# Attention with chosen blocks plus a routed low-rank expert on eight cores: front, loads and fillers in another order

## Chip, cores and metric

The kernel runs on all 8 NeuronCores of one Trainium2 chip (trn2), four on each die. Each core computes 256 of the 2048 output rows. The metric is the device time of the slowest core in microseconds (us). The profile is of one execution, taken on its slowest core, here core 5.

## What is computed

The input x is 2048 tokens by 512. It is normalised over its width (layernorm), and to x are added an attention and a routed low-rank expert of the normalised tokens:

```
q, k, v = xn @ Wq.T, xn @ Wk.T, xn @ Wv.T            # 32 heads of 16
q, k = rope(q), rope(k)
gate = einsum(q, mean of k over chunks of 64 tokens)  # own chunk always, future chunks never
allowed = the 4 chunks with the largest gate, and causal
p = softmax(where(allowed, q @ k.T / 4, -1e30));  o = p @ v
o = o * rsqrt(mean(o*o) + 1e-6) * norm_weight * sigmoid(xn @ Wg1.T @ Wg2.T)
attention = o @ Wo.T
expert = the expert with the largest logit of xn @ Wr.T + br, times its softmax weight:
         ((xn @ A_e.T) @ B_e.T) / 64
out = x + attention + expert
```

## The kernel before

Every core holds all 2048 keys (in its own order, its own 256 queries first) and its 256 queries. The program has a front, which makes keys, values, queries, chunk means and the expert, and a loop over the 32 heads.

**Front.** Products are taken in single-precision parts: a weight or token tile is written as a high part (ScalarE, `weight_high` L1117, `token_high` L1113) and a low part (VectorE, `weight_low` L1378, `token_low` L1383), and a product is three matmuls, high x high, high x low, low x high, of 128x128 by 128x512. The mean over the width is taken off the weights instead of the tokens: `weight_mean` (L655) forms it on TensorE, `centre` (L1307, keys) and `centre_pair` (L1311, values) subtract it on VectorE. Ahead of it TensorE runs 16 filler products (`keep_busy`, L645). The tokens come in four blocks of 512 (n = 0 to 3). The projections are ten units: eight of keys (two halves g of 16 heads for each block, 24 matmuls each, L703) and two of queries (16 matmul records, L715). A unit u goes through `rotate` (VectorE, four products, L1400 to L1403), `rotation_sums` (GpSimd, L1705 and L1706), `high` (ScalarE, L1142), `residual` (L487), `middle` (L1147), `lowest` (L477), and `store_parts` (SyncE, L558), by which three bf16 parts go to memory. `key_sums` (L1409) sums the rotated keys by chunk. `spread` (L667) puts the inverse deviations into PSUM bank 1 and `fold` (L1342) multiplies them into the rotation tables. The values are 16 tiles of 12 matmuls (`v_tile`, L731), which ScalarE copies out (L1134) from three banks in turn; the last eight tiles stand between the small steps at the end of the front: `turn_means(g)` and `order_means(g)` (the chunk means of heads 16g to 16g+15, L863 and L870), `turn_logits`, `gate_factor` (L883), `first_gates` (L755). Then come the expert's first product (`expert`, L940, 24 matmuls in two parts), the transposes of its hidden rows (L947) and its second product (`expert_output`, L955, eight single fp32 matmuls), put between the first ten pieces of the loop.

**Loop.** In iteration h TensorE computes the scores of head h (`scores`, L840, three groups), the values of heads h and h-1 (L855), the five pieces of head h+2 from which VectorE takes row maxima (`piece`, L817 and L822; the maxima L1530), and small transposes. The keys of a head stand in one of four places (`RING`), so SyncE loads the stack of head h+4 (three DMAs, L546) once the scores of head h are done, and piece (h+4, 0) waits for it.

**What sets the order.** Every engine runs its list in the order in which it is written, with counting semaphores between them. All DMAs are issued by SyncE, one behind the other. The transfers that matter here are, in SyncE's order before: the expert's first weights `wa`, units 6 and 7, the means and queries of heads 0 to 15, the mask rows `krows`, the first stacks, `wb`, the stores of units 8 and 9, the means and queries of heads 16 to 31 (L582, L591, six DMAs each), and five late constants (`late`: `xq` L626, then `sel`, `means`, `onorm`, `wo`, L628). In the loop:

```
for h in range(NH - RING):
    sp.wait_ge(s2_done, NG * (h + 1))      # scores of head h are done
    load_stack(h + RING)
...
if h == HB - 1:                            # TensorE, at the end of iteration 3
    pe.wait_ge(ld_b, 16 * 4)               # sel, means, onorm and wo have landed
```

## Time and profile before

| what | value |
|---|---|
| timed runs, median (lowest to highest) | 317.33 us (314.51 to 319.31), 3 runs |
| profiled execution, its own time | 313.23 us |
| its span on core 5, first to last instruction | 311.1 us |
| spans of all cores | 307.3 to 311.1 us |
| TensorE, VectorE, ScalarE, GpSimd busy | 95%, 71%, 58%, 37% of the span |
| first product of the front | at 14.88 us |
| first piece of the loop, first scores | at 143.68 and 156.83 us |
| one head in the loop | about 4.36 us |

Read it so: until 143.68 us is the front, from 156.83 us the loop over heads, and between them the expert's second product with the first pieces. The profiled execution is below the lowest of the timed runs; differences are worked out against it.

### The profile page before, as it was taken

What the parts mean: (1) busy time and instruction counts of PE and PEld (TensorE: products, weight loads), DVE (VectorE), ACT (ScalarE), POOL (GpSimd) and SP (SyncE); (2) the same over time, 40 slices, a digit from 0 to 9 for tenths busy, and PEclk for the clock granted to TensorE, in tenths of its full rate; (3) what the DMA queues carried; (4) which work ended last, traced back from release to release, by engine and by line L of the source; (5) the groups of instructions that cost most, each with busy time, mean ns of one, the idle gap of its engine ahead of it and who ended that gap; (6) DMA issues with size and microseconds to landing.
All of it is one profiled execution on the core that took longest, in us unless ns stands there. A gap on an engine that the chain in (4) does not pass through costs nothing.

```text
span 311.1 us, 9407 instructions; the slowest of 8 cores (307.3 to 311.1 us)
## 1 busy us (share of the span) xinstructions
PE 294.1 (95%) x3868; PEld 212.3 (68%) x3868; DVE 222.2 (71%) x579; ACT 179.6 (58%) x260; POOL 113.8 (37%) x127
## 2 busy tenths in 40 slices
PE   8599899999998958999999999999999999999995
PEld 8276688888866745775366667667666766676674
DVE  0549979958665442565478988989899898876663
ACT  1412536064123235824168888888888888888860
POOL 0001579395477992720003244405040220403140
PEclk9869999999999997999999999999999999999999
DMA  5999990399011865999923324423432332232001
GB/s 133 247 274 262 271 302 8 87 313 330 14 54 49 208 193 94 227 226 194 241 73 103 89 72 103 103 68 92 105 90 74 97 102 79 83 103 55 3 2 67
DMA packets 28778, 41.14 MB, mean 132 GB/s; under 512 B 7600, under 2 KB 18608, under 8 KB 28096
## 3 DMA queue, kind: packets, MB, share of 16 engines
q1 hardware_dynamic: 28736, 40.54, 49.5%
q8 instruction: 31, 0.51, 0.7%
q14 instruction: 11, 0.09, 0.1%
HBM read 32.83 MB, written 7.70 MB: 130 GB/s over the span
## 4 chain that ended last, share of the span: by engine, by line
PE 59%; DVE 2%; POOL 2%; ACT 1%; issue 0%; DVEq 0%; POOLq 0%
PE ps L817 14%; PE ps L840 14%; PE ps L855 12%; PE ps L731 5%; PE ps L955 3%; PE ps L940 2%; PE ps L1042 2%; PE ps L800 2%; PE ps L791 1%; PE ps L844 1%; PE ps L755 1%; POOL arena L487 1%; PE ps L883 1%; POOL arena L1706 1%; PE ps L822 1%; ACT arena L1147 0%
## 5 line engine op out<-in xcount | busy, mean ns | idle before, releaser
L1530 DVE TENSOR_REDUCE arena<-ps 128x1 f32<-128x512 f32 x160 | 104.8, 688 | 24.5 <-PE ps L822 16.8
L1254 ACT ACTIVATE arena<-ps 128x1024 f32<-128x1024 f32 (+1 forms) x96 | 88.0, 918 | 15.1 <-PE ps L840 11.4
L817 PE MATMUL ps<-kstack,qstack 127*32 127x512 bf16 x640 | 73.7, 385 | 0.1
L855 PE MATMUL ps<-arena,vall 128*17 128x256 f32 (+3 forms) x1024 | 62.6, 306 | 0.0
L840 PE MATMUL ps<-qstack,kstack 128*32 128x256 bf16 (+4 forms) x896 | 52.5, 253 | 0.5 <-ACT qstack L1229 0.5
L1767 POOL TENSOR_TENSOR arena<-arena,pick_sb 128x10 f32<-128x10 f32 x32 | 6.5, 204 | 111.1 <-DVE arena L1530 110.6
L840 PEld LDWEIGHTS ps<-qstack,kstack 128*32 128x32 bf16 (+1 forms) x896 | 38.1, 97 | 13.2 <-ACT arena L1254 6.4
L855 PEld LDWEIGHTS ps<-arena,vall 128*17 128x17 f32 x1024 | 35.8, 97 | 5.9 <-issue 0.2
L817 PEld LDWEIGHTS ps<-kstack,qstack 127*32 127x32 bf16 x640 | 24.4, 94 | 21.0 <-DVE arena L1530 17.5
L1142 ACT CAST arena<-arena 128x1024 bf16<-128x1024 f32 (+1 forms) x10 | 9.6, 959 | 40.1 <-POOL arena L1706 40.1
L731 PE MATMUL ps<-wh,xh 128*128 128x512 f32 x64 | 26.6, 415 | 1.4 <-POOL wl L1688 0.8
L731 PE MATMUL ps<-wl,xh 128*128 128x512 f32 x64 | 25.7, 401 | 0.0
L731 PE MATMUL ps<-wh,xl 128*128 128x512 f32 x64 | 25.5, 398 | 0.0
L822 PE MATMUL ps<-tri_sb,idb 128*32 128x64 bf16 x256 | 25.4, 193 | 0.0
L703 PE MATMUL ps<-xh,wh 128*128 128x512 f32 x56 | 22.6, 404 | 1.0 <-DVE kstack L1403 1.0
L703 PE MATMUL ps<-xh,wl 128*128 128x512 f32 x56 | 21.8, 390 | 0.0
L703 PE MATMUL ps<-xl,wh 128*128 128x512 f32 x56 | 21.8, 390 | 0.0
L1409 DVE TENSOR_REDUCE ksum<-arena 128x16 f32<-128x1024 f32 x8 | 9.8, 1220 | 15.4 <-POOL arena L1706 15.4
L1229 ACT COPY qstack<-ps 32x512 bf16<-32x512 bf16 (+1 forms) x32 | 17.6, 552 | 5.4 <-PE ps L791 4.7
L477 POOL TENSOR_TENSOR arena<-arena 128x1024 bf16<-128x1024 f32 (+1 forms) x9 | 19.1, 2118 | 2.7 <-ACT arena L1147 2.3
L487 POOL TENSOR_TENSOR arena<-arena 128x1024 f32<-128x1024 f32 (+1 forms) x9 | 18.4, 2042 | 1.9 <-ACT arena L1142 1.4
L1705 POOL TENSOR_TENSOR arena<-kstack 128x512 f32<-128x512 f32 (+1 forms) x10 | 11.8, 1176 | 16.7 <-DVE kstack L1403 16.7
(183 smaller groups left out, 514.5 us busy)
## 6 DMA issues: line engine op xcount, KB each, us to landing
k_parts<-arena SPq DMA_DIRECT2D x16, 384.0 KB, 4.7
kstack<-k_parts SPq DMA_DIRECT2D x32, 192.0 KB, 3.3
kstack<-k_parts SPq DMA_DIRECT2D x32, 128.0 KB, 3.1
qstack<-x SPq DMA_DIRECT2D x3, 1024.0 KB, 11.6
arena<-rope SPq DMA_DIRECT2D x4, 512.0 KB, 12.0
qstack<-xt SPq DMA_DIRECT2D x2, 1024.0 KB, 10.0
kstack<-k_parts SPq DMA_DIRECT2D x32, 64.0 KB, 3.0
qstack<-q_parts SPq DMA_DIRECT2D x12, 128.0 KB, 4.4
```

Source lines behind the costliest of these rows:

```text
L477: ops.tensor_tensor(parts[:, v % 4, :, 2, 0:wd], rot[:, v % 4, :, 0:wd], parts[:, v % 4, :, 1, 0:wd], ALU.subtract).then_inc(lo_done, 1)
L487: ops.tensor_tensor(rot[:, v % 4, :, 0:wd], rot[:, v % 4, :, 0:wd], parts[:, v % 4, :, 0, 0:wd], ALU.subtract).then_inc(res_done, 1)
L703: mm = pe.matmul(pbank(u, half), a[:, 0, k, m * P:(m + 1) * P], b[:, n % 2, k, :], start=(k == 0 and a is wh and b is xh), stop=(k == KT - ...
L731: mm = pe.matmul(ps[:, V_BANKS[t % len(V_BANKS)], :], a[:, n % 2, k, at:at + P], b[:, 1, k, :], start=(k == 0 and a is xh and b is wh), st ...
L817: mm = pe.matmul(o, qstack[0:P - 1, h, q0:q0 + 32], kstack[0:P - 1, h % RING, key:key + BW], start=True, stop=(r > 0), tile_position=(0, at))
L822: mm = pe.matmul(o[:, 0:CH], idb[:, at:at + 32], tri_sb[:], start=False, stop=True, tile_position=(0, at))
L840: mm = pe.matmul(dst[r:r + wide, at:at + q1 - q0], kstack[:, h % RING, j * P + r:j * P + r + wide], qstack[:, h, q0:q1], start=True, stop= ...
L855: mm = pe.matmul(PV[32 * r:32 * r + VW, q0:q1], v4[:, h, j, :], prob[:, i % PROBS, at:at + q1 - q0], start=(j in PV_FIRST), stop=(j in PV_ ...
L1229: nc.scalar.copy(qstack[KR:P, h:heads[-1] + 1:2, :], MISCB[KR:P, 0:NQ * len(heads)].rearrange("p (h c) -> p h c", c=NQ)).then_inc(misc_rea ...
L1254: nc.scalar.activation(prob[:, i % PROBS, 0:WIDTH[g]], s2_pair(i)[:, 0:WIDTH[g]], ACT.Exp, scale=float(HD) ** -0.5).then_inc(exp_done, 1)
L1530: nc.vector.tensor_reduce(mxp[:, h % 2, n:n + 1], S1[i % 2], AX.X, ALU.max).then_inc(s1_read, 1)
L1705: nc.gpsimd.tensor_tensor(rot[:, u % 4, 0, 0:wd], pr[:, 0], pr[:, 1], ALU.subtract)
```

## The change

- **Start.** 8 filler products instead of 16. The key weights are centred and split quarter by quarter: VectorE centres quarter k+1, then forms the low parts of quarter k. ScalarE takes the first token tile ahead of the first weight tile.
- **Front.** The first query unit is now unit 6, ahead of the keys of block 3 (units 7 and 8). `spread` and `fold` come earlier, the values' banks follow a list, the per-unit semaphores are now one for each of four slots. On VectorE the first pair of value weights is centred earlier, `fold(0)` stands ahead of the low parts of block 1, and the query unit 6 gets its `residual` and `lowest` there instead of on GpSimd. `turn_means(1)` and `order_means(1)` move from behind tiles 9 and 10 to behind tiles 13 and 15; `rotation_sums(8)` on GpSimd moves ahead of `lowest(7)`.
- **Loads.** The queries of heads 0 to 15 are loaded ahead of unit 7's store and the means; `wa` comes behind them, with a semaphore of its own; `krows` behind the first stack. The means and queries of heads 16 to 31 and the late constants move into the loop, behind the stack loads of heads 4 to 7. TensorE waits for the constants at the end of iteration 5 instead of 3.
- **Expert.** Its second product is three split matmuls instead of one fp32 matmul; the splits of `wb` and of the hidden rows are new work on ScalarE, GpSimd and VectorE.

```diff
-V_BANKS = (0, 1, 6)
+V_BANKS = (0, 1, 6, 0, 6, 0, 1, 6, 0, 1, 6, 0, 1, 6, 0, 1)
+def v_reads_before(t):
+    return max((i + 1 for i in range(t) if V_BANKS[i] == V_BANKS[t]), default=0)
-WARM_UP = 16
-UNITS = [(1, g, n) for n in range(NB - 1) for g in range(2)] + [(1, 0, NB - 1), (0, 0, 0), (1, 1, NB - 1), (0, 1, 0)]
+WARM_UP = 8
+UNITS = [(1, g, n) for n in range(NB - 1) for g in range(2)] + [(0, 0, 0), (1, 0, NB - 1), (1, 1, NB - 1), (0, 1, 0)]
...
-FOLDS_BEFORE_V = (1, 2, 4, 4)
+FOLDS_BEFORE_V = (1, 3, 4, 4)
-MISC_USES = [("low rank", 0), ("km turned", 0), ("km ordered", 0), ("logits", 0), ("km turned", 1), ("km ordered", 1), ("gates", 0), ("gates", 1), ("masks", 0),
+MISC_USES = [("low rank", 0), ("km turned", 0), ("km ordered", 0), ("logits", 0), ("gates", 0), ("km turned", 1), ("gates", 1), ("km ordered", 1), ("masks", 0),
...
-        lo_done = sem("lo_done")
+        lo_done = [sem(f"lo_done_{i}") for i in range(4)]
...
-            for u in range(2, 6):
+            for u in (2, 3, 4, 6, 5):
...
-            sp.wait_ge(proj_done, NU)
-            sp.dma_start(wa_sb, wa).then_inc(ld_gate, 16)
-            store_parts(6)
-            store_means(0)
-            store_parts(7)
-            load_means(0)
             sp.wait_ge(ln_step, 3 * NB)
             load_queries(0)
+            store_parts(7)
+            store_means(0)
+            load_means(0)
+            sp.wait_ge(proj_done, NU)
+            sp.dma_start(wa_sb, wa).then_inc(ld_wa, 16)
             sp.wait_ge(rot_done, NU)
-            sp.dma_start(kstack[KR:P, :, :], krows.unsqueeze(1).broadcast_to((NCH, RING, S))).then_inc(ld_rows, 16)
             for s, n in slot_uses(1, 0):
                 sp.wait_ge(st_part[s], 32 * n)
             load_stack(0)
+            sp.dma_start(kstack[KR:P, :, :], krows.unsqueeze(1).broadcast_to((NCH, RING, S))).then_inc(ld_rows, 16)
             sp.wait_ge(st_part[2], 64)
             sp.wait_ge(st_part[3], 64)
             sp.dma_start(wb_sb, wb).then_inc(ld_wb, 16)
             load_stack(1)
-            store_means(1)
             store_parts(8)
             store_parts(9)
             load_stack(2)
             load_stack(3)
-            load_means(1)
-            sp.wait_ge(x_split, NB * KT)
-            load_queries(1)
-            for s in range(4):
-                sp.wait_ge(st_part[s], 32 * len(range(s, NU, 4)))
-            sp.wait_ge(misc_done, misc_at("km ordered", 1) + 1)
-            sp.wait_ge(b_init, 1)
-            sp.dma_start(xres, xqr).then_inc(ld_res, 16)
-            for dst, src in ((sel_sb, sel), (means_sb, means), (onorm_sb, onorm), (wo_sb, wo)):
-                sp.dma_start(dst, src).then_inc(ld_b, 16)
+            def late_constants():
+                for s in range(4):
+                    sp.wait_ge(st_part[s], 32 * len(range(s, NU, 4)))
+                sp.wait_ge(b_init, 1)
+                sp.dma_start(xres, xqr).then_inc(ld_res, 16)
+                for dst, src in ((sel_sb, sel), (means_sb, means), (onorm_sb, onorm), (wo_sb, wo)):
+                    sp.dma_start(dst, src).then_inc(ld_b, 16)
             for h in range(NH - RING):
                 sp.wait_ge(s2_done, NG * (h + 1))
                 load_stack(h + RING)
+                if h == 0:
+                    store_means(1)
+                if h == 1:
+                    load_means(1)
+                if h == 2:
+                    sp.wait_ge(x_split, NB * KT)
+                    load_queries(1)
+                if h == 3:
+                    late_constants()
             for t in range(QT):
...
-                wait(pe, v_read, (0, 4, 8, 8)[n])
+                wait(pe, v_read, (0, 2, 2, 7)[n])
...
                     u = first_unit(n)
                     project_keys(u, 0)
                     project_keys(u, 1)
-                    spread(n)
+                    if n == 1:
+                        spread(1)
                     project_keys(u + 1, 0)
                     project_keys(u + 1, 1)
-                if n == NB - 2:
-                    spread(NB - 1)
+                    spread(n + 1)
                 if n < NB - 2:
                     for t in range(4 * n, 4 * n + 4):
                         v_tile(t)
-            project_keys(6, 0)
-            project_keys(6, 1)
+            for half in range(2):
+                project_queries(6, half)
             low_rank()
-            project_queries(7)
-            project_keys(8, 0)
-            project_keys(8, 1)
+            for u in (7, 8):
+                project_keys(u, 0)
+                project_keys(u, 1)
+            project_queries(9, 0)
             turn_means(0)
-            project_queries(9)
+            project_queries(9, 1)
             order_means(0)
             v_tile(8)
             turn_logits()
             v_tile(9)
-            turn_means(1)
             v_tile(10)
-            order_means(1)
+            gate_factor()
             v_tile(11)
-            gate_factor()
             v_tile(12)
             first_gates_ready()
             first_gates(0)
             v_tile(13)
+            turn_means(1)
             v_tile(14)
             first_gates(1)
             v_tile(15)
+            order_means(1)
...
-                    pe.wait_ge(hm_done, t + 1)
-                    pe.wait_ge(ld_wb, 16)
-                mm = pe.matmul(ps[:, 4 + t, :], hm[:, k, t * P:(t + 1) * P], wb_sb[:, k, :], start=(k == 0), stop=(k == KT - 1))
+                    pe.wait_ge(hm_split, t + 1)
+                    pe.wait_ge(wb_split, 2)
+                for a, b in ((hmh, wbh), (hml, wbh), (hmh, wbl)):
+                    mm = pe.matmul(ps[:, 4 + t, :], a[:, k, t * P:(t + 1) * P], b[:, k, :], start=(k == 0 and a is hmh and b is wbh),
+                                   stop=(k == KT - 1 and b is wbl))
...
-                if h == HB - 1:
+                if h == HB + 1:
                     pe.wait_ge(ld_b, 16 * 4)
...
             act.wait_ge(mean_set, 1)
             nc.scalar.activation(mv[:, 0, 0:1], mean_sb[:, 0:1], ACT.Sqrt).then_inc(sqrt_loaded, 1)
-            for k in range(KT):
+            token_high(0, 0)
+            weight_high(0)
+            for k in range(1, KT):
                 weight_high(k)
                 token_high(0, k)
             deviations(0)
...
-            turned_means(1)
-            act.wait_ge(ld_gate, 32)
+            act.wait_ge(proj_done, NU)
-            v_copy(10)
-            v_copy(11)
-            nc.scalar.copy(wah, wa_sb).then_inc(wa_high, 1)
-            for t in range(12, ST):
-                v_copy(t)
+            v_copy(11)
+            v_copy(12)
+            v_copy(13)
+            turned_means(1)
+            act.wait_ge(ld_wa, 16)
+            nc.scalar.copy(wah, wa_sb).then_inc(wa_high, 1)
+            v_copy(14)
+            v_copy(15)
+            act.wait_ge(ld_wb, 16)
+            for i in range(2):
+                nc.scalar.copy(wbh[:, 2 * i:2 * i + 2, :], wb_sb[:, 2 * i:2 * i + 2, :]).then_inc(wb_high, 1)
...
+            centre(0)
             for k in range(KT):
-                centre(k)
-            for k in range(KT):
+                if k + 1 < KT:
+                    centre(k + 1)
                 weight_low(k)
                 token_low(0, k)
             dve.wait_ge(sqrt_loaded, 1)
             statistics(0)
+            centre_pair(0)
             inverse_deviations(0)
+            centre_pair(1)
             normalise_queries()
-            centre_pair(0)
-            centre_pair(1)
             statistics(1)
+            fold(0)
             for k in range(KT):
                 token_low(1, k)
             inverse_deviations(1)
-            fold(0)
...
+            fold(2)
-            statistics(3)
-            inverse_deviations(3)
-            for k in range(KT):
-                token_low(3, k)
-            fold(2)
-            rotate(4)
-            key_sums(4)
-            rotate(5)
-            key_sums(5)
-            fold(3)
-            rotate(6)
-            rotate(7)
-            key_sums(6)
-            rotate(8)
+            statistics(3)
+            inverse_deviations(3)
+            token_low(3, 0)
+            token_low(3, 1)
+            rotate(4)
+            token_low(3, 2)
+            token_low(3, 3)
+            key_sums(4)
+            rotate(5)
+            fold(3)
+            rotate(6)
+            key_sums(5)
+            residual(nc.vector, dve, 6)
+            lowest(nc.vector, dve, 6)
+            rotate(7)
+            key_sums(7)
+            rotate(8)
...
-            dve.wait_ge(lo_done, NU)
+                    route_weight()
+            split_means(1)
+            for s in range(4):
+                dve.wait_ge(lo_done[s], len(range(s, NU, 4)))
+                if n in (1, 2):
+                    hidden_low(n - 1)
...
             rotation_sums(4)
             residual(nc.gpsimd, pool, 4)
             rotation_sums(5)
+            rotation_sums(6)
             lowest(nc.gpsimd, pool, 4)
-            rotation_sums(6)
             residual(nc.gpsimd, pool, 5)
+            rotation_sums(7)
             lowest(nc.gpsimd, pool, 5)
-            rotation_sums(7)
-            residual(nc.gpsimd, pool, 6)
             residual(nc.gpsimd, pool, 7)
-            lowest(nc.gpsimd, pool, 6)
+            rotation_sums(8)
             lowest(nc.gpsimd, pool, 7)
-            rotation_sums(8)
+            residual(nc.gpsimd, pool, 8)
             rotation_sums(9)
-            residual(nc.gpsimd, pool, 8)
             lowest(nc.gpsimd, pool, 8)
...
+            for i in range(2):
+                pool.wait_ge(wb_high, i + 1)
+                nc.gpsimd.tensor_tensor(wbl[:, 2 * i:2 * i + 2, :], wb_sb[:, 2 * i:2 * i + 2, :], wbh[:, 2 * i:2 * i + 2, :].bitcast(F32),
+                                        ALU.subtract).then_inc(wb_split, 1)
-                if h == 2:
+                if h == HB + 2:
-                if h in range(HB + 1, HB + 1 + KT):
-                    output_weights(h - HB - 1)
+                if h in range(HB + 3, HB + 3 + KT):
+                    output_weights(h - HB - 3)
```

The table `MISC_USES`, in which one PSUM bank is passed on, and ScalarE's order of copies follow from this order. How rows moved, first on TensorE around the second `turn_means` (idf times ksum), before:

```order
L731 MATMUL ps<-wh,xh 128x512
L731 MATMUL ps<-wl,xh 128x512
L731 MATMUL ps<-wh,xl 128x512
L863 MATMUL ps<-idf,ksum 32x128 [waits misc_read,ks_done]
L863 MATMUL ps<-idf,ksum 32x128
L731 MATMUL ps<-wh,xh 128x512 [waits v_read,folded]
```

and in the changed kernel, where the matmuls ahead are the last of tile 13 and those behind are of tile 14:

```order
L745 MATMUL ps<-wh,xh 128x512
L745 MATMUL ps<-wl,xh 128x512
L745 MATMUL ps<-wh,xl 128x512
L877 MATMUL ps<-idf,ksum 32x128 [waits misc_read,ks_done]
L877 MATMUL ps<-idf,ksum 32x128
L745 MATMUL ps<-wh,xh 128x512 [waits v_read]
```

Before, the step stood between tiles 9 and 10; it now stands four value tiles, the gate factor and the first gates later. Next, VectorE at the start of the program (vall holds the raw weights, wl and xl are low parts of weights and tokens), before:

```order
L1307 TENSOR_TENSOR vall<-vall,ps 128x512 [waits w_mean] x4
L1378 TENSOR_TENSOR wl<-vall,wh 128x512 [waits wh_done]
L1383 TENSOR_TENSOR xl<-qstack,xh 128x512 [waits xh_done]
L1378 TENSOR_TENSOR wl<-vall,wh 128x512 [waits wh_done]
L1383 TENSOR_TENSOR xl<-qstack,xh 128x512 [waits xh_done]
```

and in the changed kernel:

```order
L1333 TENSOR_TENSOR vall<-vall,ps 128x512 [waits w_mean] x2
L1404 TENSOR_TENSOR wl<-vall,wh 128x512 [waits wh_done]
L1409 TENSOR_TENSOR xl<-qstack,xh 128x512 [waits xh_done]
L1333 TENSOR_TENSOR vall<-vall,ps 128x512 [waits w_mean]
L1404 TENSOR_TENSOR wl<-vall,wh 128x512 [waits wh_done]
L1409 TENSOR_TENSOR xl<-qstack,xh 128x512 [waits xh_done]
```

The first low parts stand behind two centrings instead of four. Last, SyncE from the end of the front on (arena<-xq to arena<-wo are the late constants, the three kstack rows one head's stack), before:

```order
L591 DMA qstack<-q_parts 16x16x256 x5
L626 DMA arena<-xq 128x2x512 [waits st_part3,misc_done,st_part2,b_init,st_part1,st_part0]
L628 DMA arena<-sel 128x64
L628 DMA arena<-means 128x64
L628 DMA arena<-onorm 128x2
L628 DMA arena<-wo 128x2048
L546 DMA kstack<-k_parts 48x1x2048 [waits s2_done]
```

and in the changed kernel, from the load of head 6's stack on:

```order
L554 DMA kstack<-k_parts 48x1x2048 [waits s2_done]
...
L599 DMA qstack<-q_parts 16x16x256 [waits st_part1,x_split]
L599 DMA qstack<-q_parts 16x16x256 x5
L554 DMA kstack<-k_parts 48x1x2048 [waits s2_done]
...
L629 DMA arena<-xq 128x2x512 [waits st_part3,st_part2,b_init,st_part1,st_part0]
L631 DMA arena<-sel 128x64
L631 DMA arena<-means 128x64
L631 DMA arena<-onorm 128x2
L631 DMA arena<-wo 128x2048
L554 DMA kstack<-k_parts 48x1x2048 [waits s2_done]
```

The queries of heads 16 to 31 stood ahead of the loop's first stack; they now stand between the stacks of heads 6 and 7, and the constants between those of heads 7 and 8.

## Rows read from the trace of the kernel before

**Rows 1.** The page, part 1: busy us of each engine.
```profile
PE 294.1 (95%) x3868; PEld 212.3 (68%) x3868; DVE 222.2 (71%) x579; ACT 179.6 (58%) x260; POOL 113.8 (37%) x127
```

**Rows 2.** Waits of TensorE: who for whom, us in total, times, longest.
```profile
PE ps L863 <- DVE arena L1351: 3.4, 1, 3.4
PE ps L870 <- ACT arena L1195: 1.4, 1, 1.4
PE ps L703 <- DVE kstack L1403: 1.0, 1, 1.0
PE ps L731 <- POOL wl L1688: 0.8, 1, 0.8
PE ps L731 <- DVE arena L1342: 0.6, 1, 0.6
```

**Rows 3.** Timeline of TensorE, 0 to 15 us: start, us, what, idle before.
```profile
1.05 6.53 PE L645 MATMUL ps<-maskq 128*128 128x128 f32 x32 [1.05 <-DVE maskq L1413]
7.42 3.60 PE L655 MATMUL ps<-vall,maskq 128*128 128x512 f32 x8
14.88 0.77 PE L689 MATMUL ps<-xh,wh 128*128 128x512 f32 x1 [3.87 <-DVE xl L1383]
```

**Rows 4.** Stretches: busy us of each engine, granted clock (PEclk), DMA share, GB/s.
```profile
14.90:20.20 5.30, 5.30 (x13) 4.15 (x14) 3.45 (x6) 1.76 (x3) 0.00 (x0) 0.50 0.95 290
119.30:122.70 3.40, 3.40 (x9) 2.69 (x9) 1.41 (x5) 0.88 (x2) 0.16 (x1) 0.51 0.54 113
```

**Rows 5.** Timeline of VectorE at the start.
```profile
11.05 2.48 DVE L1307 TENSOR_TENSOR vall<-vall,ps 128x512 f32<-128x512 f32 x4 [10.05 <-PE ps L655]
13.45 0.69 DVE L1378 TENSOR_TENSOR wl<-vall,wh 128x512 fp32r<-128x512 f32 x1
```

**Rows 6.** Timeline of VectorE, the key sums of unit 8.
```profile
112.68 1.22 DVE L1409 TENSOR_REDUCE ksum<-arena 128x16 f32<-128x1024 f32 x1 [5.79 <-POOL arena L1706]
```

**Rows 7.** Timeline of TensorE, expert products and pieces.
```profile
137.60 0.39 PE L940 MATMUL ps<-xl,wh 128*128 128x512 f32 x1
137.83 0.39 PE L940 MATMUL ps<-xh,wl 128*128 128x512 f32 x1
...
146.40 1.13 PE L955 MATMUL ps<-arena 128*128 128x512 f32 x2
147.46 0.40 PE L817 MATMUL ps<-kstack,qstack 127*32 127x512 bf16 x4
```

**Rows 8.** Timeline of SyncE's DMA issues: start, us until the last is issued.
```profile
114.25 4.60 SPq L582 DMA_DIRECT2D mstack<-m_parts  x6
118.96 3.73 SPq L591 DMA_DIRECT2D qstack<-q_parts  x6
...
147.67 0.40 SPq L626 DMA_DIRECT2D arena<-xq  x1
...
150.71 0.43 SPq L628 DMA_DIRECT2D arena<-wo  x1
...
159.12 1.79 SPq L546 DMA_DIRECT2D kstack<-k_parts  x3
163.50 1.77 SPq L546 DMA_DIRECT2D kstack<-k_parts  x3
```

**Rows 9.** Timeline of TensorE: scores of head 1, piece (4, 0).
```profile
160.46 0.28 PE L840 MATMUL ps<-qstack,kstack 128*32 128x256 bf16 x4
...
165.49 0.41 PE L817 MATMUL ps<-kstack,qstack 127*32 127x512 bf16 x4
```

**Rows 10.** Issue to landing of L546 at 159.12 us (three DMAs).
```profile
DMA to landing us min/median/max: 2.9/3.0/3.3
```

**Rows 11.** Issue to landing of L628 (four DMAs).
```profile
DMA to landing us min/median/max: 5.2/5.8/7.6
```

**Rows 12.** The page, part 6: wo alone (KB, median us to landing).
```profile
arena<-wo SPq DMA_DIRECT2D x1, 1024.0 KB, 7.6
```

**Rows 13.** Issue to landing of the means' store L574 at 109.9 us.
```profile
DMA to landing us min/median/max: 4.4/4.4/4.4
```

**Rows 14.** Issue to landing of the stores L558 at 128.3 to 131.2 us.
```profile
DMA to landing us min/median/max: 11.6/12.1/13.1
```

93 lines of the change are left out of this document (50 added, 43 removed).

## The prediction

> **What bounds the kernel now.** I read the page first: TensorE is busy 95% of the span, VectorE 71% [rows 1], so an edit pays by what it takes out of TensorE's list. Then the waits of TensorE [rows 2]: five waits in the middle of the front, 0.6, 0.8, 1.0, 1.4 and 3.4 us, and ahead of them the one before the first product, 3.87 us [rows 3]. Then its stretches: the reader is to see that it ran at the granted clock 0.5, the lower level of 1.2 GHz, from 14.9 to 20.2 us, behind the 3.87 us of idleness, and from 119.3 to 122.7 us, behind the 3.4 and 1.4 us [rows 4]. In the loop no wait for a DMA is among TensorE's, and one head takes 163.50 - 159.12 = 4.38 us [rows 8]. So the front can give back its waits and slow stretches, and the loop has nothing to give but can lose.
>
> **The sum's base.** The profiled execution took 313.23 us, 311.1 of them span. The median of the timed runs is 317.33. The sum is made in differences against 313.2 and then put on the median, so I take that the differences are the same.
>
> **Start: 0 us.** The chain from the means to the first product was 3.87 us: four centrings in 2.48, then wl and xl at about 0.6 each [rows 3, 5]. Now it is one centring, ScalarE's cast, wl, xl, about 4 x 0.6 = 2.5 to 2.7: 1.2 us less, if the first token tile has landed. Against that, half the filler (3.3 us instead of 6.5 [rows 3]) ends near 4.3 us, and the means start when the weights land, not warmed up as long. A filler has a quarter of the columns of a mean's product, and 16 of them took 6.53 us where 4 such products took 3.60 [rows 3]: 0.41 us each, or 1.63 for as many columns as 0.90 buys later. So the fillers ran at the lower level, and the means may begin there too. I set the later end of the means against the shorter chain: zero. Bounds: -3 (chain -1.2, and the slow stretch of 14.9 to 20.2 us mostly spared, where 5.3 us at half clock cost 2.65) and +4.8 (third rival).
>
> **Values of block 0: -1.3.** The wait of 0.8 on GpSimd's wl goes since the first pair is centred ahead of `inverse_deviations` and `normalise_queries`, 1.3 us earlier. The 0.6 for `fold(0)` goes since the fold stands ahead of four low parts of about 0.6 us. What is late next is `spread(2)`: it needs `fold(1)`, and by my trace of both lists the two meet within 0.1 us. Bounds -1.4 and 0.
>
> **End of the front: -7.3.** The wait of 3.4 us is for the key sums of unit 8. They began at 112.68 because VectorE had waited 5.79 us for GpSimd's rotation sums [rows 6], which stood in its list behind two `residual`s and two `lowest`s of units 6 and 7. Now one pair of these is on VectorE, `rotation_sums(8)` is ahead of `lowest(7)`, and above all nothing on TensorE asks for the sums until tile 13 is done. So 3.4 goes, and with it the 1.4 (the copy behind it) and the slow stretch, 3.4 us at 0.51, worth 1.7 [rows 2, 4]. The 1.0 us before unit 8 goes since a query unit, `low_rank` and a key unit stand between `rotate(5)` and its reader. That is -7.5. What is late next: `wa` is issued behind the loads of the means, so ScalarE's and GpSimd's splits of it end later; by my trace of the lists the last quarter costs `expert(0)` 0.2. The first gates need the means, issued by about 115 us against TensorE's arrival near 117. Bounds -7.5 and -3.3 (fourth rival).
>
> **Expert: -2.0.** A second product in fp32 took 147.46 - 146.40 = 1.06 us; three split matmuls step by 137.83 - 137.60 = 0.23 each [rows 7], and I add 0.1 for the change from the bf16 piece ahead (an estimate): 0.79. Eight products, of which two stand together: 6 x 0.27 + 0.4 = 2.0. New splits lie beside it: wb on GpSimd behind `wal` and `masked(1)`, which I find ready within 0.5 us of its reader. Bounds -2.5 and -1.
>
> The front gives 1.3 + 7.3 + 2.0 = 10.6 us: head 0's scores end near 148.5 instead of 159.1.
>
> **Loop: +5.1.** This is the part that the small waits of before don't show. Let T be the end of head 0's scores, heads 4.36 us apart. A stack takes 1.8 us to issue, six means loads 3.7 to 4.6, six query loads 3.7, and from xq to wo 150.71 - 147.67 = 3.0, to the end 3.5 [rows 8]. SyncE, by its new order:
>
> - T: stack 4, store of means, to T+2.2. T+4.4: stack 5, to 6.2; the store has landed (1.8 + 4.4 [rows 13]). Means loads to 9.9.
> - Stack 6 at 9.9 to 11.7, its turn was 8.7. Queries to 15.5.
> - Stack 7 at 15.5 to 17.3, its turn was 13.1. Constants: wo issued at 20.3, end 20.8.
> - Stack 8 at 20.8 to 22.6, its turn was 17.4.
>
> TensorE needs stack k at the third head's end plus 165.49 - 163.50 = 2.0 us [rows 8, 9]; the last of three DMAs is issued 1.2 late and lands in 3.3 [rows 10]. Stack 6: 14.4 against 15.1, no wait. Stack 7: 20.0 against 19.4, 0.6. The wait for the constants is at the end of iteration 5, T + 21.8 + 1.35 = 23.1 (scores of head 1 began 1.34 after 159.12 [rows 8, 9]). wo took 7.6 us to land [rows 12]: T + 27.9. Stack 8, behind that megabyte, lands about 1 us later, 28.9, against a need at 23.8. So TensorE resumes 5.1 us late, and being the bound it does not win that back. The DMAs of this queue do slow one another: stores issued at 128.3 to 131.2 behind other loads landed in 11.6 to 13.1 us, alone in the loop stacks land in 3.0 [rows 10, 14]. Bounds: 2.4 for a landing in 5.2 [rows 11], 9.6 for one in 12.1.
>
> The Trainium skill has, in the page "DMA: Bandwidth & Descriptors", section "Anatomy of one DMA — SWDGE (gpsimd) path", about 2.0 us fixed and the bytes at 436 GB/s. For wo that is an estimate of 4.4 us, with which the wait would be 1.6 and the time 308.3. The trace's 7.6 for the same transfer is what I use.
>
> **Clock behind that wait: +2.4.** After 3.87 and after 3.4 + 1.4 us of idleness 5.3 and 3.4 us followed at half clock [rows 3, 4], a loss of 2.65 and 1.7. Four to five idle microseconds in the loop should bring the same: 2.4, bounds 0 and 3.4.
>
> **Sum.** -10.6 + 5.1 + 2.4 = -3.1: 310.1 us for the profiled kind of execution, 314.2 for the median. A measurement of this kernel can tell about 2%, 6.3 us, from no change.
>
> **Rivals.**
> 1. The constants come in time. For: 5.2 us is among the landings of their group [rows 11]. Against: wo is the last and largest, and even 5.2 leaves 2.4 of wait. With 2.4 and no slow stretch: -10.6 + 2.4 = -8.2, 309.1 us.
> 2. Slower than before: the loads in the loop collide. q loads, constants and stacks 7 to 9 share one queue; if wo lands as the stores did, in 12.1 [rows 14], the wait grows by 4.5 and the slow stretch to 3.4: -3.1 + 4.5 + 1.0 = +2.4, 319.7 us. It turns slower from a landing of 7.6 + 3.1 = 10.7. Against: those stores stood behind a megabyte of wb, stacks and mask rows at once; in the loop stacks alone land in 3.0 [rows 10].
> 3. The filler did need to be 16. Four means at 1.8 instead of 0.9 us cost 3.6, less 1.2 for the shorter chain; and all 24 products of unit 0 at half clock instead of half of them cost another 2.4: +4.8, 319.0 us. For: the 6.5 us of filler were slow themselves. Against: TensorE then idles less ahead of the first product. The Trainium skill, page "TensorE: Matmul & The Clock Gate", section "Part 1: The HAM clock gate", says that the throttled state is the default and that activity releases it, which is this rival's way; the trace has both levels, and the slow fillers agree.
> 4. The front's gap moves instead of closing: the first gates wait for means that land late. A landing of 4.4 [rows 13] for loads issued by 115.2 gives 2.3 of wait, and a slow stretch 1.7: +4.0, 318.2 us.
>
> **Chances.** Forecast 0.56, its own range 310.5 to 318; rivals 0.17, 0.09, 0.10, 0.08. The range 308.0 to 319.5 takes in the first rival, and the third and fourth. Faster by over 2% (under 311.0): most of rival 1 and the forecast's lower edge, 0.24. Slower by over 2% (over 323.7) needs two rivals at once: 0.05. Within: 0.71.
>
> **What would show it.** Right: no wait over 0.5 us on TensorE between 40 us and the first piece; that piece near 135 us; the first scores near 146; then in iterations 5 and 6, some 20 to 29 us after head 0's scores, waits on `ld_b` and on a stack of 4 to 5 us together and a granted clock of 0.5 behind them. Wrong: a loop without a DMA wait (rival 1); landings of wo over 10 us (rival 2); the means at the lower level and a first product after 15.5 us (rival 3); idleness ahead of the first gates (rival 4); or a front that gains well under 10 us.

## The result, and the profile after

The changed kernel took 321.09 us, the median of 4 runs (320.13 to 323.16), beside 316.39 for the kernel before: a ratio of 1.0177, 95% interval [1.0091, 1.0263]. It is slower, since the interval leaves out 1, but whether by 2% is open. The time lies above the predicted range of 308.0 to 319.5. Ratios here and below leave out executions in which a whole die was disturbed.

The profiled execution took 320.63 us. The cores of the changed kernel: span and mean granted clock.

```profile
core 0: 310.3 us, clock 0.983
core 1: 318.3 us, clock 0.977
core 2: 308.6 us, clock 0.987
core 3: 314.4 us, clock 0.977
core 4: 316.5 us, clock 0.978
core 5: 312.9 us, clock 0.978
core 6: 308.9 us, clock 0.982
core 7: 314.3 us, clock 0.978
```

See first that they lie 9.7 us apart, where the kernel before had 307.3 to 311.1. The time is that of the slowest, so what differs from core to core now counts. TensorE's waits on core 1 of the changed kernel (L-numbers of the scores are 14 higher than before):

```profile
PE ps L831 <- DMA kstack<-k_parts: 5.9, 3, 4.4
PE ps L702 <- DVE xl L1409: 2.9, 1, 2.9
PE ps L877 <- DVE ksum L1435: 1.8, 1, 1.8
PE ps L680 <- DVE arena L1368: 1.7, 1, 1.7
PE ps L668 <- DMA vall<-wqkv: 1.6, 1, 1.6
PE ps L689 <- DVE qstack L1359: 1.4, 1, 1.4
PE ps L831 <- issue: 1.1, 1, 1.1
...
PE ps L769 <- DMA mstack<-m_parts: 0.9, 1, 0.9
PE ps L854 <- DMA arena<-wo: 0.8, 1, 0.8
```

All five waits of [rows 2] are gone or smaller: 3.4, 1.4 and 0.8 are gone, for 1.0 and 0.6 there are 0.5 (L728) and 0.3 (L745). The 2.9 on L702 is what is left of the 3.87 ahead of the first product. In their place stand five others: for the weights' landing, for `normalise_queries` (L689), for `fold(1)` (L680), for the key sums ahead of the first turned means (L877) and for the means (L769). And the loop, which waited for no DMA, waits 6.7 us for them.

To add the stages up I took from TensorE's timelines of all eight cores the first rows of four lines. Means over the cores, in us (the first two columns count from zero and from there; "expert" is the first product of `expert`, "head 0" the first product with the values behind its scores):

| kernel | block 0's values done | to expert | to head 0 | to TensorE's last | last of the slowest core |
|---|---|---|---|---|---|
| before | 45.2 | 90.6 | 22.2 | 148.2 | 307.8 |
| changed | 44.6 | 86.5 | 22.0 | 156.6 | 315.0 |
| predicted gain (-) or loss | -1.3 | -7.3 | -2.0 | +7.5 | |
| measured | -0.6 | -4.0 | -0.2 | +8.5 | +7.3 |

So the loop lost about what was forecast (1.0 us more), and the front gave back 4.8 us of 10.6. That makes +3.6 for the mean core; the slowest core lies another 3.7 us further from the mean than before (5.3 instead of 1.6), which gives the +7.3. These are two executions, one of each kernel. Over the changed kernel's four timed executions the slowest core's span lies 3.1 to 6.6 us above the mean of the cores, 4.9 on average; over 32 executions of the kernel before, measured beside the runs below, 2.5 on average. So that last term is nearer to 2.5 than to 3.7, and the medians lie only 4.7 us apart.

The loop on core 1. SyncE's issues, and TensorE's rows with a wait:

```profile
160.92 1.78 SPq L554 DMA_DIRECT2D kstack<-k_parts  x3
162.75 4.80 SPq L590 DMA_DIRECT2D mstack<-m_parts  x6
167.59 2.56 SPq L554 DMA_DIRECT2D kstack<-k_parts  x3
170.25 3.75 SPq L599 DMA_DIRECT2D qstack<-q_parts  x6
174.05 3.76 SPq L554 DMA_DIRECT2D kstack<-k_parts  x3
177.99 0.40 SPq L629 DMA_DIRECT2D arena<-xq  x1
...
179.88 0.43 SPq L631 DMA_DIRECT2D arena<-wo  x1
```

```profile
172.41 0.40 PE L831 MATMUL ps<-kstack,qstack 127*32 127x512 bf16 x4 [0.63 <-DMA kstack<-k_parts]
181.34 0.62 PE L831 MATMUL ps<-kstack,qstack 127*32 127x512 bf16 x4 [4.40 <-DMA kstack<-k_parts]
188.81 0.29 PE L854 MATMUL ps<-qstack,kstack 128*32 128x256 bf16 x4 [0.80 <-DMA arena<-wo]
190.34 0.40 PE L831 MATMUL ps<-kstack,qstack 127*32 127x512 bf16 x4 [0.86 <-DMA kstack<-k_parts]
```

Read the second of the long waits against the queue: the stack issued at 174.05 is head 7's, behind the queries, and its three issues alone took 3.76 us. The last of them is issued at 176.68, TensorE needs it at 176.94, and it lands 4.5 us behind its issue. So TensorE waits 4.40 us; wo lands 8.9 us behind its issue and costs 0.8, head 8's stack behind it 0.9. Then the stretch behind it (busy us of PE, PEld, DVE, ACT, POOL; PEclk; DMA share; GB/s):

```profile
181.00:185.00 4.00, 3.66 (x53) 2.63 (x54) 2.06 (x6) 0.37 (x1) 0.00 (x0) 0.50 1.04 381
```

TensorE is busy at the granted clock 0.50, 1.2 GHz, for 6.8 us in all by the clock record, which is 3.4 us lost. Waits and clock make 0.63 + 4.40 + 0.80 + 0.86 + 3.4 = 10.1, where this core needs 9.8 us more than 148.2.

### The profile page after: what moved, and what is told of

Read it like the earlier page. It is cut to its first block, busy times and chain, and to the rows that moved or that the text cites. A ratio compares the mean times of both kernels' runs of the same rounds, so it can differ in the third digit from the quotient of the medians.

```text
span 318.3 us, 9389 instructions; the slowest of 8 cores (308.6 to 318.3 us)
## 1 busy us (share of the span) xinstructions
PE 293.7 (92%) x3860; PEld 211.2 (66%) x3860; DVE 230.6 (72%) x583; ACT 181.8 (57%) x262; POOL 115.4 (36%) x127
## 4 chain that ended last, share of the span: by engine, by line
PE 49%; DVE 15%; DMA 14%; POOL 9%; SPq 6%; issue 3%; ACT 1%; DVEq 0%; POOLq 0%
PE ps L831 12%; PE ps L854 12%; PE ps L869 11%; DMA qstack<-x 4%; DMA kstack<-k_parts 4%; DVE xl L1409 3%; POOL arena L1745 3%; POOL arena L1746 3%; PE ps L702 3%; DMA arena<-wa 3%; SPq L590 3%; DMA vall<-wqkv 3%; DVE arena L1343 2%; PE ps L972 2%; SPq L554 2%
## 5 line engine op out<-in xcount | busy, mean ns | idle before, releaser
L831 PE MATMUL ps<-kstack,qstack 127*32 127x512 bf16 x640 | 75.1, 391 | 7.0 <-DMA kstack<-k_parts 5.9
L869 PE MATMUL ps<-arena,vall 128*17 128x256 f32 (+3 forms) x1024 | 64.0, 311 | 0.0
L854 PEld LDWEIGHTS ps<-qstack,kstack 128*32 128x32 bf16 (+1 forms) x896 | 38.5, 97 | 13.8 <-issue 6.0
L831 PEld LDWEIGHTS ps<-kstack,qstack 127*32 127x32 bf16 x640 | 24.7, 95 | 26.5 <-DVE arena L1559 15.9
L869 PEld LDWEIGHTS ps<-arena,vall 128*17 128x17 f32 x1024 | 36.5, 98 | 6.3 <-issue 0.6
L745 PE MATMUL ps<-wh,xh 128*128 128x512 f32 x64 | 25.8, 404 | 0.3 <-DVE arena L1368 0.3
L745 PE MATMUL ps<-wh,xl 128*128 128x512 f32 x64 | 25.0, 390 | 0.0
L745 PE MATMUL ps<-wl,xh 128*128 128x512 f32 x64 | 24.9, 390 | 0.0
L716 PE MATMUL ps<-xh,wl 128*128 128x512 f32 x56 | 21.8, 389 | 0.0
L716 PE MATMUL ps<-xl,wh 128*128 128x512 f32 x56 | 21.8, 389 | 0.0
L1288 ACT COPY arena<-ps 128x256 f32<-128x256 f32 x29 | 11.0, 381 | 14.0 <-PE ps L869 14.0
L495 POOL TENSOR_TENSOR arena<-arena 128x1024 f32<-128x1024 f32 x8 | 17.5, 2200 | 1.4 <-DVE ksum L1435 1.4
L486 POOL TENSOR_TENSOR arena<-arena 128x1024 bf16<-128x1024 f32 x8 | 17.5, 2200 | 0.0
```

The source lines that it names most:

```text
L486: ops.tensor_tensor(parts[:, v % 4, :, 2, 0:wd], rot[:, v % 4, :, 0:wd], parts[:, v % 4, :, 1, 0:wd], ALU.subtract).then_inc(lo_done[v % 4 ...
L495: ops.tensor_tensor(rot[:, v % 4, :, 0:wd], rot[:, v % 4, :, 0:wd], parts[:, v % 4, :, 0, 0:wd], ALU.subtract).then_inc(res_done[v % 4], 1)
L716: mm = pe.matmul(pbank(u, half), a[:, 0, k, m * P:(m + 1) * P], b[:, n % 2, k, :], start=(k == 0 and a is wh and b is xh), stop=(k == KT - ...
L745: mm = pe.matmul(ps[:, V_BANKS[t], :], a[:, n % 2, k, at:at + P], b[:, 1, k, :], start=(k == 0 and a is xh and b is wh), stop=(k == KT - 1 ...
L831: mm = pe.matmul(o, qstack[0:P - 1, h, q0:q0 + 32], kstack[0:P - 1, h % RING, key:key + BW], start=True, stop=(r > 0), tile_position=(0, at))
L854: mm = pe.matmul(dst[r:r + wide, at:at + q1 - q0], kstack[:, h % RING, j * P + r:j * P + r + wide], qstack[:, h, q0:q1], start=True, stop= ...
```

## The experiments

Three questions: is the loop's loss the place of the loads, or the earlier end of the front; where did the front's gain go; and does a version without the losses beat both kernels. Each ratio is to the kernel before, measured on the same chip beside it. The same means as above, of one execution each, for all twelve:

| run | ratio, 95% interval | block 0 | to expert | to head 0 | to the last | slowest |
|---|---|---|---|---|---|---|
| b_loads_in_loop | none (326.7 us in each of two executions, against 315.0) | 44.9 | 91.6 | 22.2 | 156.9 | 321.1 |
| a_loads_back | 1.0059 [0.9993, 1.0125] | 45.0 | 87.0 | 21.6 | 153.6 | 311.1 |
| a_spread | 0.9949 [0.9909, 0.9989] | 44.6 | 88.6 | 21.6 | 148.4 | 308.9 |
| b_start | 1.0023 [0.9993, 1.0053] | 44.9 | 90.3 | 22.2 | 148.3 | 309.4 |
| a_filler16 | 1.0208 [1.0144, 1.0272] | 44.9 | 86.9 | 21.5 | 156.8 | 314.0 |
| a_masks_first | 1.0150 [1.0086, 1.0214] | 44.6 | 86.9 | 21.7 | 156.2 | 313.0 |
| a_wa_early | 1.0339 [1.0291, 1.0386] | 44.8 | 92.5 | 21.1 | 157.0 | 318.9 |
| a_best | 1.0117 [1.0041, 1.0194] | 45.2 | 92.4 | 21.7 | 148.4 | 311.3 |
| s_norm | 0.9849 [0.9783, 0.9915] | 44.8 | 85.9 | 21.2 | 148.6 | 305.8 |
| s_fold | 0.9893 [0.9820, 0.9965] | 45.1 | 85.8 | 21.9 | 148.2 | 304.7 |
| s_means | 0.9807 [0.9742, 0.9872] | 44.9 | 85.8 | 21.5 | 148.5 | 303.7 |
| s_all | 0.9766 [0.9717, 0.9816] | 43.9 | 83.7 | 21.8 | 148.4 | 303.0 |

### The loop's part alone, and undone

b_loads_in_loop is the kernel before with SyncE's loop of the changed one. These calls are taken out ahead of the loop, and TensorE's and GpSimd's waits for the constants come two heads later, as in the changed kernel (not shown):

```diff
             for h in range(NH - RING):
                 sp.wait_ge(s2_done, NG * (h + 1))
                 load_stack(h + RING)
+                if h == 0:
+                    store_means(1)
+                if h == 1:
+                    load_means(1)
+                if h == 2:
+                    sp.wait_ge(x_split, NB * KT)
+                    load_queries(1)
+                if h == 3:
+                    late_constants()
```

> The kernel before with the loop's part of the change alone: second means and queries and the constants behind the stacks of heads 4 to 7, and the waits for them two heads later. My theory: the same 7.5 us are lost with the old front, 316.4 + 7.5 = 324, with a 4 to 6 us wait for the stack of head 8 and a half-clock stretch of 6.8 us near 195 us. Rival (the loss needs the new front's crowded queue): 316 to 318.

a_loads_back, the changed kernel with these four calls ahead of the loop (the store of the means too, which the kernel before had ahead of unit 8's store).

> The changed kernel with the second half's means and queries and the constants issued ahead of the score loop, where the kernel before had them. My theory (these loads sit ahead of the stack of head 8 in SyncE's queue): all eight cores need 155.7 to 158.0 us from the first product with the values to TensorE's last now, where they needed 148.2; that falls back to about 148, the 4.0 to 5.9 us wait for the stack and the half-clock stretch of 6.8 us behind it go, and the time is about 313.5 us. Rival (the stack is late because the front ends earlier and the stores and loads of the parts crowd the queue anyway): the wait only moves to stack 4 or 5, and the time stays above 318.

The first lost 8.7 us in the loop with the old front, so the place of the loads is enough. Waits of its slowest core in the loop:

```profile
PE ps L822 <- DMA kstack<-k_parts: 6.6, 2, 4.6
```

The same core waits 3.5 us more for the queries of heads 0 to 15, but that stands in the front, at 131.5 us; why it comes was not tried. It is a part of the 1.0 us by which the stage to the expert is longer than before, and of this run's 326.7 us.

The second gave back only 3.0 of the 8.5 us: here the rival held in its place, not in its price (a wait for the stack of head 4 on every core, 2.8 to 4.5 us, but a ratio of 1.0059 and not one above 318 us). The front ends earlier, so the same loads ahead of the loop now end behind its first turn. SyncE and TensorE's wait on core 2 of a_loads_back, whose head 0 was done at 149.8:

```profile
150.23 1.54 SPq L631 DMA_DIRECT2D arena<-wo  x1
151.81 3.73 SPq L554 DMA_DIRECT2D kstack<-k_parts  x6
```

```profile
PE ps L829 <- DMA kstack<-k_parts: 3.3, 1, 3.3
```

wo's megabyte is issued right ahead of head 4's stack. Hence a_spread: the constants while SyncE is idle ahead of the loop, means and queries in halves of three issues.

```diff
+            late_constants()
+
             for h in range(NH - RING):
                 sp.wait_ge(s2_done, NG * (h + 1))
...
                 if h == 0:
                     store_means(1)
-                if h == 1:
-                    load_means(1)
-                if h == 2:
+                if h in (1, 2):
+                    load_means(1, h - 1)
+                if h in (3, 4):
                     sp.wait_ge(x_split, NB * KT)
-                    load_queries(1)
-                if h == 3:
-                    late_constants()
+                    load_queries(1, h - 3)
```

> The changed kernel with the constants issued behind the stack of head 3, ahead of the loop, and the second means and queries in the loop in halves of three issues: the means behind the stacks of heads 5 and 6, the queries behind those of 7 and 8, so that no turn of the loop issues more than 1.8 + 2.4 = 4.2 us against a turn of 4.6 us. My theory (a queue that issues more in a turn than the turn lasts runs late, and wo's megabyte ahead of a stack delays it): no wait for a stack over 1 us, no half-clock stretch in the loop, 148 us from the first product with the values to the end instead of 156.5, and 321.1 - 8.3 = 312.8. Rival (the front's end leaves the stacks of heads 4 and 5 late by itself, as with the loads back ahead of the loop, where it was 153.8): 152 or more, 316 or more.

On seven of eight cores 148.2 to 148.6 us behind head 0, on one 149.1, and no half clock in the loop before its end: the whole loss is gone, and the ratio falls from 1.0177 to 0.9949. What the reader is to take from it: here no turn issues more than it lasts, and wo stands ahead of no stack that is waited for. Which of the two edits brings how much was not tried apart.

### The start

b_start is the kernel before with `WARM_UP = 8` and quarters centred and split one by one; a_filler16 the changed kernel with `WARM_UP = 16`.

> The kernel before with the start's part alone: 8 filler passes for 16, the first weights centred and split quarter by quarter. My prediction's term was 0 (bounds -3 and +4.8). From the changed kernel's trace: first product of the projections at 13.1 us instead of 14.6 (median of the cores), but with more spread from core to core (11.8 to 16.6, against 14.0 to 15.2), since the means then wait for the weights' landing; values of block 0 about 1.5 us earlier at the median and not at all on the slowest. Time within 1 us of the kernel before. Rival (the short filler costs clock): slower by 1.5 or more.

> The changed kernel with 16 filler products at the start again (32 matmuls for 16). My theory (the means of the first weights wait for their landing, not for the filler): on cores whose weights land late (first projection product at 14 us or later) nothing changes, on the early ones it comes up to 3 us later; the slowest core and the time stay within 1 us of 321. Rival (the shorter filler lets the clock fall for longer at the start): the half-clock stretch there shortens from 6.8 to 3.4 us on the slow cores and the time falls by about 2 us, to 319.

In b_start the first product comes at 13.0 us instead of 14.6 (mean), the first of block 0's values at 32.1 instead of 33.2, but they are done only 0.3 earlier: TensorE now waits 0.6 to 2.2 us between them for `fold(0)` and on seven cores 0.2 to 2.6 us for wl, where before it waited 0.6 to 0.7 and on two cores 0.8 to 0.9.

For a_filler16 see first how far one execution can be trusted. Eight kernels of this document have the changed kernel's front as it is up to here (changed, a_loads_back, a_spread, a_masks_first, a_wa_early, a_best, s_fold, s_means): their first products lie at 13.3 to 13.9 us and block 0's values at 44.6 to 45.2, means over the cores. a_filler16, with 13.8 and 44.9, lies among them, and its ratio (1.0208 beside 1.0177) is not told apart either. Only the half clock of the first 35 us is less, 2.6 us on the mean against 3.8 to 5.5 in the eight. So the shorter filler may cost some clock, but nothing that reaches the end of block 0 or the time. The rival that gave 319 falls.

### Copies and loads ahead of the first piece

On cores 1, 3 and 5 the first piece waited for "issue". ("issue" means that the profile shows nothing that it waited for.) ScalarE on core 1 of the changed kernel:

```profile
139.21 2.00 ACT L1246 CAST wh<-arena 128x1024 fp32r<-128x1024 f32 x2 [4.65 <-DMA arena<-wb]
141.23 1.01 ACT L1250 COPY qstack<-ps 32x1024 bf16<-32x1024 bf16 x1
```

The piece began at 142.33, when the copy of the mask rows (L1250) had ended: it had stood behind the wait for wb. a_masks_first puts it ahead:

```diff
-            act.wait_ge(ld_wb, 16)
-            for i in range(2):
-                nc.scalar.copy(wbh[:, 2 * i:2 * i + 2, :], wb_sb[:, 2 * i:2 * i + 2, :]).then_inc(wb_high, 1)
-
...
             first_mask_rows()
+            act.wait_ge(ld_wb, 16)
+            for i in range(2):
+                nc.scalar.copy(wbh[:, 2 * i:2 * i + 2, :], wb_sb[:, 2 * i:2 * i + 2, :]).then_inc(wb_high, 1)
```

> The changed kernel with ScalarE's two copies of the second expert weights (and its wait for their landing) behind the copy of the first mask rows instead of ahead of it. Theory (those copies hold back the first score piece by the landing of 1 MB): the unexplained 0.7 to 1.7 us ahead of the first piece on cores 1, 3 and 5 go, and the time falls by 0 to 1.5 us, to about 320. Rival (the expert's second product then waits for the split weights instead): the wait moves behind the first piece and the time stays at 321.

```profile
137.11 1.00 ACT L1246 COPY qstack<-ps 32x1024 bf16<-32x1024 bf16 x1 [3.31 <-PE ps L793]
138.14 2.00 ACT L1266 CAST wh<-arena 128x1024 fp32r<-128x1024 f32 x2
```

From the expert to the first piece all cores now take 6.4 to 6.6 us (6.4 to 9.4 in the changed kernel). On every core a wait of 0.6 us for GpSimd's half of the weights comes in ahead of the second products, so the theory and its rival both hold in part. The ratio, 1.0150 beside 1.0177, does not tell the two kernels apart.

a_wa_early moves `sp.dma_start(wa_sb, wa)` from behind `load_means(0)` to ahead of `store_parts(7)`.

> The changed kernel with the load of wa issued ahead of the store of unit 7 and the means' way through memory, near 105 us instead of 117. Theory (on the late cores the expert waits for wa: it landed at 128 to 130 us on cores 1, 4 and 7, ScalarE's and GpSimd's halves follow, and TensorE's wait stands as issue or POOL xl): the waits of 0.2 to 0.5 us for the low half go, the first piece comes up to 1 us earlier on those cores, and the time is 320 to 321. Rival (wa's megabyte now collides with the means' store and load): first gates later on every core, time 322 or more.

The rival held, and strongly. SyncE on core 0 of a_wa_early, and what TensorE waited for:

```profile
109.08 0.45 SPq L606 DMA_DIRECT2D arena<-wa  x1
110.44 2.78 SPq L566 DMA_DIRECT2D k_parts<-arena  x2
113.26 0.60 SPq L582 DMA_DIRECT2D m_parts<-kmp  x1
121.89 3.82 SPq L590 DMA_DIRECT2D mstack<-m_parts  x6
```

```profile
PE ps L769 <- DMA mstack<-m_parts: 5.9, 1, 5.9
```

The means' 48 KB took 8.6 us to memory, where they took 4.7 on core 1 of the changed kernel. The Trainium skill, page "DMA: Bandwidth & Descriptors", section "Queues, rings and completion order", says that a DMA engine takes the descriptors of a ring in their order; the trace agrees: wa, issued at 109.08, lands at 120.0 us, and the small store behind it at 121.9. a_best carried this edit with a_spread and a_masks_first, and was spoilt by it: its stage to the expert takes 92.4 us, as a_wa_early's 92.5, and its loop 148.4.

> The changed kernel with the loads spread as in the run of that name, wa early, and the copies of the second expert weights behind the first mask rows. If the three losses are separate and the front's gain is real: first product with the values at 153 (median of the cores), 148 to the end, time near 311 on the slowest core, 4 under the kernel before of the same runs. If the front's gain on the slowest core is nothing (late landings of the first weights), the time is that of the kernel before within 2 us.

### The front's new waits, one by one

These start from a_spread, whose loop is clean. s_norm:

```diff
             statistics(0)
+            inverse_deviations(0)
+            normalise_queries()
             centre_pair(0)
-            inverse_deviations(0)
             centre_pair(1)
-            normalise_queries()
```

> The kernel with the loads spread (a_spread), and the normalising of the queries ahead of the two centre_pair calls again, as the kernel before had it. Theory (VectorE's two tensor_scalars of SBUF data and GpSimd's wl beside them hold each other up: 2.6 to 2.8 us each behind the centre pairs, 0.54 us each in the kernel before): each is 0.54 us again, turn_queries' wait of 1.3 to 1.4 us is gone, the values of block 0 begin about 1.2 us earlier on every core, measured from the first product of the projections (19.3 us now at the median of the cores, then about 18.1), and the time falls by 0 to 1.2 us from 312.7. Rival (the tensor_scalars are slow for another reason, such as the order behind the centring): they stay over 2 us.

VectorE and, behind it, GpSimd, on core 1 of the changed kernel:

```profile
28.53 5.33 DVE L1359 TENSOR_SCALAR qstack<-qstack,arena 128x512 f32<-128x512 f32 x2
```

```profile
28.58 4.99 POOL L1728 TENSOR_TENSOR wl<-vall,wh 128x1024 fp32r<-128x1024 f32 x2 [28.14 <-ACT wh L1177]
```

The same two on core 4 of s_norm:

```profile
22.09 1.00 DVE L1361 TENSOR_SCALAR qstack<-qstack,arena 128x512 f32<-128x512 f32 x2
...
28.98 2.01 DVE L1352 TENSOR_SCALAR arena<-arena 128x4 f32<-128x4 f32 x1
```

```profile
26.18 4.79 POOL L1730 TENSOR_TENSOR wl<-vall,wh 128x1024 fp32r<-128x1024 f32 x2 [25.74 <-ACT wh L1179]
```

Two normalisings take 1.00 us alone and 5.33 (2.64 and 2.77) beside GpSimd's two, in step with them; in s_norm it is the tiny one of 128x4 that meets GpSimd and takes 2.01 instead of 0.17. The Trainium skill, page "SBUF — State Buffer", section "Who interferes with whom", says that VectorE and GpSimd share one pair of ports by an exclusive lock held for a whole instruction, and that a `tensor_scalar` can claim it; the trace agrees. In s_norm both waits went, the 1.4 for the normalising and the 1.6 for `fold(1)`, which stands behind the normalising in VectorE's list and was late by the same collision: on cores 1, 4 and 5, where nothing else changed on TensorE up to there, it is gone too. But block 0 gained nothing on the mean (44.8 us). The value weights are centred later, and on five cores TensorE now waits for their low part:

```profile
PE ps L747 <- POOL wl L1730: 2.4, 1, 2.4
```

That is core 2; on cores 0, 3, 6 and 7 it is 0.6, 1.9, 3.0 and 2.0. Behind it cores 2, 3 and 6 have 3.4 to 6.8 us at half clock, from 32 to 36 us on. It is the 0.8 of [rows 2], the wait that the changed kernel's order had taken away. The new order brings it: a_spread, s_fold and s_means, which centre first, have it on no core, and s_all, which normalises first, on five (0.2 to 2.9 us). The gain stands in the stage behind.

s_fold sets `fold(1)` ahead of block 2's low parts, s_means `store_means(0)` ahead of `store_parts(7)`.

> a_spread with fold(1) ahead of the four low halves of block 2's tokens. Theory: the wait of 1.6 us ahead of spread(2), for which the prediction said 0.1, goes, since fold(1) then ends near 51 us and not at 57. Whether it reaches the end: if the front is then bound by TensorE, low_rank and the first piece come 1.6 us earlier; if it is bound by the chain of rotations and key sums on VectorE and GpSimd, the wait ahead of turn_means(0) grows from 1.1 to 2.7 us and the time stays at 312.7. I hold the second for likelier, since that wait is already there.

> a_spread with the store of the first means ahead of the store of unit 7 in SyncE's queue. Theory (the first gates wait for the means' way through memory, 0.2 to 3.9 us by the core, and their store is issued 3 us after they are ready): store and load 2 to 3 us earlier, first gates at most 8.0 us behind gate_factor on all cores, slowest core's first piece near 142 instead of 146, time 310 to 311. Rival (the load waits for traffic, not for its issue): no change.

The stage to the expert takes 86.5 to 87.0 us in the four runs with the changed front (changed, a_filler16, a_loads_back, a_masks_first); a_spread's own 88.6 has 3.9 and 3.5 us of waits for the means on two cores, so I compare with the four; against a_spread each edit would seem to give 2.8. The ratios tell s_means and s_all apart from a_spread's 0.9949 [0.9909, 0.9989], but not s_norm and s_fold. s_fold went against what I held for likelier: the wait of 1.6 us shrank to 0.4 to 0.5, the one ahead of the turned means stayed at 1.0 to 1.8 us, and 1.1 us passed on. s_means did as written. SyncE on its core 4, the slowest:

```profile
110.99 0.45 SPq L582 DMA_DIRECT2D m_parts<-kmp  x1
112.32 0.91 SPq L566 DMA_DIRECT2D k_parts<-arena  x2
115.78 4.73 SPq L593 DMA_DIRECT2D mstack<-m_parts  x6
```

From `gate_factor` to the first gates all eight cores take 7.5 to 7.6 us (7.9 to 11.6 in a_spread), and the slowest core comes 5.2 us nearer.

s_all has all three and a_masks_first.

> a_spread with all three edits (normalising first, fold(1) early, means' store first) and the copies of the second expert weights behind the first mask rows. If the waits are separate: first product with the values near 151 us (median of the cores), 148.2 behind it, time 308 to 310, 5 us under the kernel before. If rotations and sums bind the front, 311 to 312.

```profile
core 1: 298.1 us, clock 0.994
...
core 3: 306.3 us, clock 0.989
```

From block 0 to the expert it takes 83.7 us: the three edits gave 1.0 to 1.1 each and 3.2 together. s_all took 307.7 us beside 314.3 (ratio 0.9766, interval below 1): it beats both kernels. Its slowest core is late by the start: 2.9 us of wait for wl, which normalising first brought, and behind it 6.8 us at half clock, from 34 to 41 us.

## Why the prediction was wrong

The forecast was -3.1 us for the profiled kind of execution, measured was +7.3. Of the 10.4 us between them the front's gain makes 5.8, the slowest core 3.7 and the loop 1.0, each rounded. So the step that failed is the front: a gain of 10.6 was forecast and 4.8 came. Of the prediction's own signs, "no wait over 0.5 us on TensorE between 40 us and the first piece" shows it: on core 1 there were 1.7, 1.8 and 0.9.

- **Start, 0.** Near zero by luck. The two sides that were to cancel did not: the chain is 1.0 us shorter (2.85 against 3.87), but the means end no later (at 10.5 us on the mean, against 10.7), and the first product comes 1.3 us sooner. What took that back is a wait behind it, the next term's. The means now wait for the weights (0 to 2.5 us by the core), and first products lie at 11.8 to 15.9 us instead of 14.0 to 14.9. That widening between the cores was not in the sum.
- **Values of block 0, -1.3.** Measured -0.6 with the start, and executions of this same front differ by as much (44.6 to 45.2), so a gain is not shown. The waits of 0.8 and 0.6 went or shrank to 0.3, but I moved `normalise_queries` behind the centrings at its old duration. It met GpSimd's wl, took 5.3 us instead of 1.0, and TensorE waited 1.3 to 2.4 us for it.
- **End of the front, -7.3.** Measured -4.0, inside its bounds. The 3.4, the 1.4 and the slow stretch went as said (the stretch on seven cores of eight). "The two meet within 0.1 us" for `spread(2)` failed: 0.6 to 1.7 us, by the same collision. The 1.0 before unit 8 came back as 1.1 to 1.8 before `turn_means(0)`. And the first gates did wait for the means, 0.2 to 2.2 us on five cores, which was rival 4 in small: their store is issued 3 us behind their being ready, and their loads on core 1 at 117.7 to 121.5 us instead of by 115. wa's split cost 0.2 to 0.5 on three cores, for a forecast of 0.2. With all three taken out s_all has -6.9.
- **Expert, -2.0.** Measured -0.2. The second products gave 1.2 on all cores but core 5, which had 3.4 us at half clock there. A split product takes 0.90 us from its start to the next piece's, not 0.79, since the change of kind costs 0.1 on the way in and again on the way out; and the two that stand together took 1.91 us before, not 2.12, and take 1.60 now. So six gave 0.15 each and the pair 0.3, for 0.27 and 0.4. 0.9 on the mean went to the first piece, which I had not connected with wb: ScalarE's new wait for it has the mask rows queued behind.
- **Loop, +5.1, and clock, +2.4.** Right in size, +8.5 against +7.5, and b_loads_in_loop and a_spread show the cause; but the agreement is in part luck, as the terms are others. The wait came one step sooner, at head 7's stack (4.4 us against 0.6). On core 1, from the issue of head 4's stack on, that stack's issue begins at 17.5 us and not at 15.5, as the means' loads took 4.8 and head 6's stack 2.6; its last DMA is issued 2.6 us behind its first and not 1.2, and lands in 4.5 and not 3.3. wo and head 8, which were to cost the 5.1, then cost 1.7: wo landed in 8.9 against 7.6, but TensorE was late by then itself. The half clock cost 3.4 on seven cores, the upper bound, and 1.7 on the eighth.
- **The slowest core.** I added terms on one core. A kernel whose waits were for engines became one whose waits are for landings, and these differ by core: 3.7 us of the miss in the two profiled executions, about 2.5 over many. That the landings make the spread is read from the waits of the cores; no run shows it by itself.

Rivals 1 and 3 fell. Rival 2 foretold the direction, slower than before, but not by its mechanism: wo landed in 7.4 to 8.9 us and not in 12, and the loop lost 8.5 of the 13.0 us that it asked for. Rival 4 came in small.

## What to carry to other kernels

Write down for each engine what is queued behind a new wait; the one of wb ahead of the mask rows (0.7 to 1.7 us on three cores) was between two things with nothing to do with each other. Loads that share a queue with a ring of buffers have a budget per turn, its length less the ring's own issues; split them to fit, and keep a megabyte from standing ahead of a small transfer that is waited for (a_spread did both at once). Before moving an elementwise instruction, see what GpSimd does at its new time, and who waits for the instruction that it pushes back. Before reading half a microsecond out of one execution, look how far executions of the same code differ there.

## What the runs showed of the hardware

- VectorE's `tensor_scalar` on 128x512 fp32 in SBUF took 0.54 us alone and 2.6 to 2.8 beside GpSimd's `tensor_tensor` of 2.4; one of 128x4 took 0.17 and 2.0. Four low parts of tokens with both operands in SBUF took 6.5 instead of 2.5. Statistics (2.47 us for four) and rotations with an operand in PSUM (0.68 each) were not slowed beside GpSimd.
- A 48 KB store issued 4 us behind a 1 MB load landed in 8.6 us instead of 4.7, and TensorE's wait grew to 5.9.
- Six small issues took SyncE 3.75 us, but the three of a stack behind them 3.76 instead of 1.78 (core 1 of the changed kernel; what slowed them was not tried).
